# Splitting the weight loads of an eight-core macaron kernel between two DMA queues

## The chip, the cores and the metric

The kernel runs on one Trainium2 chip as one program on 8 cores. Each core works on its own sequence of 4096 tokens and does not talk to the others. The time of an execution is the device time of the slowest core, in microseconds (us). Five engines work side by side on a core: TensorE (PE, matmuls, with its weight loads as PEld), VectorE (DVE), ScalarE (ACT), GpSimd (POOL) and SyncE (SP). Each runs its own instructions in their written order, and they meet through semaphores. A DMA is an instruction of the engine that issues it: if it waits for a semaphore, everything behind it on that engine waits too.

## The reference, cut to what matters

```python
x = x + 0.5 * ffn0(layernorm(x), W1, b1, W2, b2, scale)       # 1024 -> 4096 -> 1024, gelu, plus a low-rank term
x = x + attention(layernorm(x), c_attn_w, c_proj_w)           # one head of 1024, rope, causal, T = 4096
x = x + 0.5 * ffn0(layernorm(x), W1, b1, W2, b2, scale)
x = x + 0.5 * ffn1(layernorm(x), w_freq_real, w_freq_imag)    # real(ifft(fft(x) @ w)) + bias
x = x + mamba(layernorm(x), W_in, conv_w, ..., W_out, W_nl)   # 1024 -> 4232, conv of 16, state scan, -> 1024 -> 1024
x = x + 0.5 * ffn1(layernorm(x), w_freq_real, w_freq_imag)
# x: (8, 4096, 1024) float32, one batch entry for each core
```

## The kernel before

The activations live transposed in HBM (`x_cur`, 1024 x 4096, float32). All big weights are cast once at the start from float32 to bf16 copies in HBM, by DMAs of the GpSimd queue. The phases then run one after the other: `phase_ffn0`, `phase_attn`, `phase_ffn0` again, `phase_mkM`, `phase_ffn1`, `phase_mamba`, `phase_ffn1`. Inside a phase the tokens are taken in four blocks of 1024 (in `phase_ffn1` eight of 512), each as two halves of 512, which is one PSUM bank of a matmul's output.

There is no scheduler. `Rec.emit` writes each instruction on the list of its engine, with the semaphore waits it needs, and the engine runs its list in the order in which the Python code emitted it. `Buf.load(eng, ...)` emits a load on the queue of `eng`, waits for the mark that the last user of the buffer set, and counts on a semaphore named after the buffer, with a "g" behind it for GpSimd.

Weights are streamed through four buffers of 128 x 2048 bf16: `wa`, `wb`, `wc`, `wd`. Every loop over output tiles alternates between two of them (in the second feed-forward product between the pairs wa+wc and wb+wd), so that one is loaded while the other is used. All of these loads are issued by GpSimd, whose queue carries nearly nothing else in those loops. The loops are:

- `phase_ffn0`, first product (matmuls L558, closing matmul L566): 32 tiles `ht`, 18 matmuls each, weights `w1t_bf` of 256 KB; buffers wa and wb in turn. ScalarE evicts (L577). SyncE issues nothing inside this loop.
- `phase_ffn0`, second product (L640, then L647 and the closing L654): 8 tiles `ot`, 2 halves of 34 matmuls, two loads of 512 KB per tile: wa and wc for even `ot`, wb and wd for odd. For each half SyncE loads a piece of `x_cur` into `xr`, VectorE adds the product to it (L669), and SyncE stores it. So the list of SyncE reads, for each tile: load half 0, store half 0 (waits for VectorE), load half 1, store half 1 (waits for VectorE).
- `phase_attn`, q and k (L703, L711): 16 steps for a block, each with a low and a high group of 9 matmuls. The low group's weights come into wa or wc, those of the high group into wb or wd. VectorE applies the rotation (L760 to L781), its result lies in the upper half of `wc`, and SyncE stores it and loads the next cosines.
- `phase_attn`, v (L703 and L711 again): 8 weight tiles of 2 steps, wa and wb in turn; each step ends in a transpose (L808), an eviction (L816) and a store by SyncE.
- `phase_attn`, output projection (L1035, L1042): 8 tiles of 2 halves, wa and wb in turn, `xr` loaded, added to (L1057) and stored as in the second product.
- `phase_mamba`: input projection (L1260, 34 tiles, wa and wb), convolution (L1312; its loads from `conv_hbm` into wa and wb are issued by SyncE already), output projection (L1707, wa and wb, no SyncE work in the loop), and `w_nl` (L1760 to L1772, wc and wd, with `xr` loaded, used in L1786 and L1793 and stored).

The pattern of the loops in which SyncE works, from the second product:

```python
for ot in range(8):
    wbuf = ("wa", "wc") if ot % 2 == 0 else ("wb", "wd")
    # the two loads of 512 KB stand here in the order of the code
    for half in range(2):
        # 34 matmuls, the last is gl
        xv = bufres[xrb].load("sync", ...)            # piece of x_cur
        sm = r.emit("vector", ..., wait=[gl, xv])     # L669
        stm = r.dma("sync", ..., xrb, wait=[sm])      # store to x_cur
```

Of the kernel before, what the change touches and what calls it, by code (L numbers as in the profile page):

```python
# [184 lines left out]
def build_program(phases=ALL_PHASES, debug_out=(), mamba_tc=4, dram_out=()):  # L185
# [62 lines left out]
    with es:  # L248
        sb = {}
# [53 lines left out]
        for i in range(8):  # L303
            psum[i] = es.enter_context(nc.psum_tensor(f"p{i}", [128, 512], F32))

        bankres = {i: Res() for i in range(8)}
        bufres = {n: Buf(r, n) for n in (
            "wa", "wb", "wc", "wd", "xt", "xlt", "big0", "big1", "xsq",
# [149 lines left out]
        def phase_ffn0():  # L458
# [48 lines left out]
            for tb in range(4):  # L507
# [40 lines left out]
                for ht in range(32):  # L548
                    wbuf = "wa" if ht % 2 == 0 else "wb"
                    wm = bufres[wbuf].load(  # L550
                        "gpsimd", sb[wbuf][:, 0:1024].rearrange("p (k m) -> p k m", k=8),
                        wbf["w1t"].rearrange("(k p) m -> p k m", p=128)
                        [:, :, ht * 128:(ht + 1) * 128], wait=INIT + [castm["w1t"]])
                    for half in range(2):
                        bk = (ht * 2 + half) % 4
                        for kch in range(8):
                            r.emit("tensor", lambda h, kch=kch, half=half, bk=bk,
                                   wbuf=wbuf: h.matmul(  # L558
                                psum[bk][:, :],
                                sb[wbuf][:, kch * 128:(kch + 1) * 128],  # L560
                                sb["xlt"][:, kch * 1024 + half * 512:
                                          kch * 1024 + half * 512 + 512],
                                start=(kch == 0), stop=False),
                                wait=([wm, bankres[bk].wait()] if kch == 0 else []) +
                                     ([ln0, ln1] if (kch == 0 and ht == 0) else []))
                        gl = r.emit("tensor", lambda h, ht=ht, half=half, bk=bk: h.matmul(  # L566
                            psum[bk][:, :],
                            sb["evs"][0:1, (ht // 8) * 1024 + (ht % 8) * 128:
                                      (ht // 8) * 1024 + (ht % 8) * 128 + 128],
                            sb["urow"][0:1, (ht // 8) * 1024 + half * 512:  # L570
                                       (ht // 8) * 1024 + half * 512 + 512],
                            start=False, stop=True),
                            wait=[urm, lora[0]] if ht == 0 and half == 0 else (),
                            inc=("mm", 1))
                        w1last = gl
                        hm = r.emit("scalar", lambda h, ht=ht, half=half, bk=bk:
                                    h.activation(  # L577
                            out=sb["hsb"][:, ht * 1024 + half * 512:
                                          ht * 1024 + half * 512 + 512],
                            in_=psum[bk][:, :], func=AF.Gelu,  # L580
                            bias=sb["b1_pp"][:, ht:ht + 1]),
                            wait=[gl] + ([bufres["hsb"].wait()] if ht == 0 and half == 0 else []))
                        bankres[bk].set(hm)
                    bufres[wbuf].set(w1last)
# [38 lines left out]
                for ot in range(8):  # L623
                    wbuf = ("wa", "wc") if ot % 2 == 0 else ("wb", "wd")
                    wms = []
                    for gi, wb_ in enumerate(wbuf):
                        wms.append(bufres[wb_].load(
                            "gpsimd",
                            sb[wb_][:, 0:2048].rearrange("p (k m) -> p k m", k=16),
                            wbf["w2t"].rearrange("(k p) m -> p k m", p=128)  # L630
                            [:, gi * 16:(gi + 1) * 16, ot * 128:(ot + 1) * 128],
                            wait=INIT + [castm["w2t"]]))
                    ip = ot // 2
                    qh = ot % 2
                    for half in range(2):
                        bk = (ot * 2 + half) % 4
                        for kch in range(32):
                            wb_ = wbuf[kch // 16]
# [54 lines left out]
        def phase_attn():  # L693
            XS0, XS1 = 0, 512
            for tb in range(4 if "A" in ATTN_PARTS else 0):
# [20 lines left out]

                def wload(mt, wbuf):
                    return bufres[wbuf].load(
                        "gpsimd",
                        sb[wbuf][:, 0:1024].rearrange("p (k m) -> p k m", k=8),  # L720
                        wbf["wqkvt"].rearrange("(k p) m -> p k m", p=128)
                        [:, :, mt * 128:(mt + 1) * 128], wait=INIT + [castm["wqkvt"]])
# [294 lines left out]
            for tb in range(4 if "C" in ATTN_PARTS else 0):  # L1017
# [5 lines left out]
                for ot in range(8):  # L1023
                    wbuf = "wa" if ot % 2 == 0 else "wb"
                    wm = bufres[wbuf].load(
                        "gpsimd",
                        sb[wbuf][:, 0:1024].rearrange("p (k m) -> p k m", k=8),
                        wbf["wprojt"].rearrange("(k p) m -> p k m", p=128)
                        [:, :, ot * 128:(ot + 1) * 128], wait=INIT + [castm["wprojt"]])
# [150 lines left out]
        def phase_mamba():  # L1180
# [52 lines left out]
            for tc in range(mamba_tc):  # L1233
# [13 lines left out]
                for mt in range(34):  # L1247
                    mw = 128 if mt < 33 else 8
                    wbuf = "wa" if mt % 2 == 0 else "wb"
                    wm = bufres[wbuf].load(  # L1250
                        "gpsimd",
                        sb[wbuf][:, 0:8 * mw].rearrange("p (k m) -> p k m", k=8),
                        wbf["w_in"].rearrange("(k p) m -> p k m", p=128)
                        [:, :, mt * 128:mt * 128 + mw], wait=INIT + [castm["w_in"]])
# [441 lines left out]
                for ot in range(8):  # L1696
                    wbuf = "wa" if ot % 2 == 0 else "wb"
                    wm = bufres[wbuf].load(
                        "gpsimd",
                        sb[wbuf][:, 0:2048].rearrange("p (k m) -> p k m", k=16),  # L1700
                        wbf["w_out"].rearrange("(k p) m -> p k m", p=128)
                        [:, :, ot * 128:(ot + 1) * 128], wait=INIT + [castm["w_out"]])
# [45 lines left out]
                for ot in range(8):  # L1748
                    wbuf = "wc" if ot % 2 == 0 else "wd"
                    wm = bufres[wbuf].load(  # L1750
                        "gpsimd",
                        sb[wbuf][:, 0:1024].rearrange("p (k m) -> p k m", k=8),
                        wbf["w_nl"].rearrange("(k p) m -> p k m", p=128)
                        [:, :, ot * 128:(ot + 1) * 128], wait=INIT + [castm["w_nl"]])
# [117 lines left out]
        if "attn" in phases:  # L1872
            phase_attn()
# [46 lines left out]
```

How the kernel before makes its waits and increments, by code:

```python
            def run(h):  # L132
                for (eng, fn, waits, inc) in self.items:
                    if eng != engname:
                        continue
                    for (s, v) in waits:
                        h.wait_ge(sems[s], v)
                    ins = fn(h)
                    if inc is not None:
                        ins.then_inc(sems[inc[0]], inc[1])
```

## Time and profile before

| what | value |
|---|---|
| runs | 13188.95 and 13359.64 us, median 13274.29 us |
| the profiled execution | 13235.9 us |
| span of its slowest core (core 2) | 13234.3 us |
| spans of the 8 cores | 13133.3 to 13234.3 us |
| mean granted TensorE clock of the cores | 0.761 to 0.772 of full speed |
| PE busy (share of the span) | 7756.4 us (59%) |
| DVE, ACT, POOL busy | 17%, 15%, 6% |

The busy time of PE is that of matmuls whose ends are modelled: they overlap, and eight matmuls of 512 columns that are listed at 379 ns each take 1.90 us together. So a busy sum says less than the distance between starts. "Idle before" counts only the time in which an engine stood still, and "<-" names what ended it. SPq is the queue of SyncE; a DMA's row gives the time in which it is issued, and "to landing" the time from issue until its semaphore is there.

### The profile page before, as it was taken

The page shows a single profiled execution, that of the slowest core. Times are in us where ns is not written, and L with a number is a line of the kernel's source. Part 1 is how long each engine was busy: PE and PEld are TensorE (multiplying, and loading weights), DVE is VectorE, ACT ScalarE, POOL GpSimd, SP SyncE. Part 2 cuts the span into 40 slices and gives each one's busy share as a digit, 9 for nine tenths or more (in the row PEclk, how much of TensorE's full clock was granted, in tenths as well). Part 3 has the DMA queues.
Part 4 walks back from the last instruction along what each step waited for, and adds up shares of the span by engine and source line. Part 5 has one row for each costly group of instructions (what it writes and reads, how often), then busy time and mean ns, then how long its engine had stood idle before and what let it go on. Part 6 is the DMA issues. An engine that isn't in the chain of part 4 may idle for free.

```text
span 13234.3 us, 96655 instructions; the slowest of 8 cores (13133.3 to 13234.3 us)
## 1 busy us (share of the span) xinstructions
PE 7756.4 (59%) x27930; PEld 2984.1 (23%) x28400; DVE 2247.5 (17%) x4331; ACT 1990.1 (15%) x3102; POOL 756.2 (6%) x899
## 2 busy tenths in 40 slices
PE   0379876555445555498778452855764675575453
PEld 0023222111111221132223110332232233133111
DVE  0010112222100001101110123023113113202221
ACT  0111110000122221011110000212112111121200
POOL 0011110000000000011110000000000100000000
PEclk9899987777777777699889776856765775795676
DMA  9633223222333334332223312201200210220113
GB/s 128 81 81 83 66 62 84 59 62 64 89 100 107 110 102 126 96 83 65 64 76 111 91 52 62 52 1 32 60 20 6 71 35 5 55 52 5 53 51 95
DMA packets 717426, 893.10 MB, mean 67 GB/s; under 512 B 314528, under 2 KB 507488, under 8 KB 714856
## 3 DMA queue, kind: packets, MB, share of 16 engines
q1 hardware_dynamic: 636208, 591.76, 16.0%
q0 software_dynamic: 75520, 284.64, 10.7%
q10 hardware_dynamic: 5200, 10.49, 0.2%
q8 instruction: 260, 4.26, 0.1%
q14 instruction: 238, 1.95, 0.1%
HBM read 785.27 MB, written 232.14 MB: 77 GB/s over the span
## 4 chain that ended last, share of the span: by engine, by line
PE 50%; DMA 17%; DVE 13%; issue 7%; ACT 6%; another core or an unknown queue 4%; SPq 1%; DVEq 1%; ACTq 0%; POOLq 0%
PE p L640 7%; PE p L558 6%; DMA sb_big<-kf_hbm 4%; DMA sb_xt<-x_cur 4%; PE p L1312 4%; PE p L1260 4%; PE p L373 3%; DMA sb_xr<-x_cur 3%; PE p L1533 3%; PE p L389 3%; PE p L955 2%; PE p L894 2%; PE p L1835 2%; DVE sb_xsq L432 2%
## 5 line engine op out<-in xcount | busy, mean ns | idle before, releaser
L373 PE MATMUL p<-sb_xt,sb_ones_colf 128*1 128x512 f32 x768 | 439.0, 736 | 1528.3 <-DMA sb_xt<-x_cur 1528.3
L385 ACT ACTIVATE sb_xsq<-sb_xt 128x512 f32<-128x512 f32 x384 | 241.6, 629 | 3720.8 <-DMA sb_xt<-x_cur 3214.2
L894 PE MATMUL p<-sb_big,sb_wc 128*128 128x512 bf16 x1123 | 406.7, 532 | 574.1 <-DMA sb_big<-kf_hbm 569.0
L373 PEld LDWEIGHTS p<-sb_xt,sb_ones_colf 128*1 128x1 f32 x768 | 71.3, 96 | 1889.1 <-issue 1889.1
L558 PE MATMUL p<-sb_xlt,sb_wa 128*128 128x512 bf16 x2000 | 489.3, 384 | 9.9 <-issue 3.3
L558 PE MATMUL p<-sb_xlt,sb_wb 128*128 128x512 bf16 x2000 | 479.7, 379 | 23.8 <-DMA sb_wb<-w1t_bf 13.3
L669 DVE SCALAR_TENSOR_TENSOR sb_xr<-p,sb_xr 128x512 f32<-128x512 f32 x128 | 88.5, 691 | 2358.9 <-PE p L654 1440.2
L577 ACT ACTIVATE sb_hsb<-p,sb_b_pp 128x512 bf16<-128x512 f32 x512 | 351.7, 687 | 769.6 <-PE p L566 769.5
L397 DVE TENSOR_SCALAR sb_stat<-p 1x512 f32<-1x512 f32 x48 | 32.6, 679 | 2372.2 <-PE p L389 2372.2
L955 PE MATMUL p<-sb_hsb,sb_wd 128*128 128x512 bf16 x1119 | 325.0, 438 | 149.5 <-ACT sb_wd L948 147.6
L1533 PE MATMUL p<-sb_xsq,sb_scr 64*128 64x128 f32 x1024 | 398.8, 491 | 20.7 <-DVE sb_xsq L1515 2.7
L1835 PE MATMUL p<-sb_xlt,sb_hsb 128*128 128x512 bf16 x992 | 269.1, 416 | 214.2 <-DVE sb_xlt L437 213.0
L389 PE MATMUL p<-sb_xsq,sb_ones_colf 128*1 128x512 f32 x768 | 362.0, 592 | 10.1 <-ACT sb_xsq L385 0.3
L1260 PE MATMUL p<-sb_xlt,sb_wa 128*128 128x512 bf16 x1068 | 284.9, 425 | 71.7 <-DVE sb_usb L1238 53.1
L894 PEld LDWEIGHTS p<-sb_big,sb_wc 128*128 128x128 bf16 x1152 | 138.5, 126 | 827.3 <-issue 795.1
L432 DVE TENSOR_TENSOR sb_xsq<-sb_xt,p 128x512 f32<-128x512 f32 x384 | 264.0, 687 | 231.2 <-PE p L426 195.3
L1509 PE MATMUL p<-sb_urow,sb_ones_rowb 1*64 1x128 bf16 x256 | 72.1, 282 | 391.5 <-ACT sb_wd L1492 391.5
L1260 PE MATMUL p<-sb_xlt,sb_wb 128*128 128x512 bf16 (+1 forms) x1064 | 276.5, 416 | 22.4 <-DMA sb_wb<-w_in_bf 9.4
L422 PE MATMUL p<-sb_stat,sb_ones_rowf 1*128 1x512 f32 x96 | 97.9, 1121 | 311.0 <-DVE sb_stat L419 311.0
L1533 PEld LDWEIGHTS p<-sb_xsq,sb_scr 64*128 64x128 f32 x1024 | 255.4, 309 | 91.3 <-issue 59.7
L437 DVE TENSOR_TENSOR sb_xlt<-sb_xsq,p 128x512 bf16<-128x512 f32 x384 | 263.8, 687 | 41.9 <-DVE sb_xsq L432 2.3
L1312 PE MATMUL p<-sb_big,sb_wb 128*128 128x512 bf16 x1004 | 236.0, 391 | 49.5 <-ACT sb_big L1329 48.3
(258 smaller groups left out, 10191.0 us busy)
## 6 DMA issues: line engine op xcount, KB each, us to landing
sb_big<-kf_hbm SPq DMA_DIRECT2D x144, 1024.0 KB, 7.1
sb_xt<-x_cur SPq DMA_DIRECT2D x48, 2048.0 KB, 10.2
sb_xr<-x_cur SPq DMA_DIRECT2D x256, 256.0 KB, 3.6
x_cur<-sb_xr SPq DMA_DIRECT2D x256, 256.0 KB, 2.5
sb_wa<-w1t_bf POOLq DMA_DIRECT2D x128, 256.0 KB, 3.6
sb_wb<-w1t_bf POOLq DMA_DIRECT2D x128, 256.0 KB, 3.7
x_cur<-sb_big SPq DMA_DIRECT2D x16, 2048.0 KB, 7.9
sb_wa<-conv_hbm SPq DMA_DIRECT2D x36, 512.0 KB, 4.1
```

The costliest lines, as they stand in the source:

```text
L373: r.emit("tensor", lambda h, c=c, tw=tw: h.matmul(psum[6][0:1, 0:tw], sb["ones_colf"][:, 0:1], sb["xt"][:, c * tw:(c + 1) * tw], start=(c ...
L389: smm = r.emit("tensor", lambda h, c=c, tw=tw: h.matmul(psum[7][0:1, 0:tw], sb["ones_colf"][:, 0:1], sb["xsq"][:, (c % 2) * tw:(c % 2) * t ...
L432: r.emit("vector", lambda h, c=c, tw=tw: h.tensor_mul(sb["xsq"][:, 0:tw], sb["xt"][:, c * tw:(c + 1) * tw], psum[6][:, 0:tw]), wait=[bmm, ...
L558: wbuf=wbuf: h.matmul(psum[bk][:, :], sb[wbuf][:, kch * 128:(kch + 1) * 128], sb["xlt"][:, kch * 1024 + half * 512: kch * 1024 + half * 51 ...
L577: h.activation(out=sb["hsb"][:, ht * 1024 + half * 512: ht * 1024 + half * 512 + 512], in_=psum[bk][:, :], func=AF.Gelu, bias=sb["b1_pp"][ ...
L640: wb_=wb_: h.matmul(psum[bk][:, :], sb[wb_][:, (kch % 16) * 128:(kch % 16 + 1) * 128], sb["hsb"][:, kch * 1024 + half * 512: kch * 1024 + ...
L894: r.emit("tensor", lambda h, kch=kch, koff=koff, bs=bs: h.matmul(psum[bs][:, :], sb["wc"][:, kch * 128:(kch + 1) * 128], sb["big0"][:, kof ...
L955: lambda h, dh=dh, kc=kc, kb=kb, dkb=dkb: h.matmul(psum[2 + dh][:, :], sb["wd"][:, 512 + kc * 128:512 + (kc + 1) * 128], sb["hsb"][:, (kb ...
L1260: bk=bk, wbuf=wbuf, mw=mw: h.matmul(psum[bk][0:mw, :], sb[wbuf][:, kch * mw:(kch + 1) * mw], sb["xlt"][:, kch * 1024 + half * 512: kch * 1 ...
L1312: tb_=tb_, base=base, wbuf=wbuf: h.matmul(psum[bk][:, :], sb[wbuf][:, k * 128:(k + 1) * 128], tb_[:, base + th * 512 + k: base + th * 512 ...
L1533: cl=cl: h.matmul(psum[bk][:, cl:cl + 128], sb["hts"][0:64, hd * 256 + pc * 128: hd * 256 + pc * 128 + 128], sb["xsq"][0:64, 0:128], start ...
L1835: xl_base=xl_base: h.matmul(psum[bk][:, :], sb["hsb"][:, kch * 1024 + mt * 128: kch * 1024 + (mt + 1) * 128], sb["xlt"][:, xl_base + kch * ...
```

## The change

A small function chooses the queue by the buffer's name. Loads into wa and wc stay with GpSimd, loads into wb and wd go to SyncE. It is used at all seven places where a weight tile is loaded in a loop; buffers, sizes, waits and the place of each load in the code stay as they were.

```diff
+        def weng(b):
+            return "gpsimd" if b in ("wa", "wc") else "sync"
...
 # phase_ffn0, first product
                     wm = bufres[wbuf].load(
-                        "gpsimd", sb[wbuf][:, 0:1024].rearrange("p (k m) -> p k m", k=8),
+                        weng(wbuf), sb[wbuf][:, 0:1024].rearrange("p (k m) -> p k m", k=8),
...
 # phase_ffn0, second product
                     for gi, wb_ in enumerate(wbuf):
                         wms.append(bufres[wb_].load(
-                            "gpsimd",
+                            weng(wb_),
...
 # wload() of phase_attn (q, k and v), the output projection of phase_attn, and in
 # phase_mamba the input projection, w_out and w_nl, each alike
-                        "gpsimd",
+                        weng(wbuf),
```

The loads of `phase_mkM` and the convolution's name their queue themselves and are not touched. A load into wb or wd now stands on SyncE's list at the place where the code emits it: in the second product, the loads of an odd tile come right behind the store of the second half of the even tile before it.

## Rows read from the trace of the kernel before

**Rows 1.** The page: span, and the chain that ended last, by engine.

```profile
span 13234.3 us, 96655 instructions; the slowest of 8 cores (13133.3 to 13234.3 us)
...
PE 50%; DMA 17%; DVE 13%; issue 7%; ACT 6%; another core or an unknown queue 4%; SPq 1%; DVEq 1%; ACTq 0%; POOLq 0%
```

**Rows 2.** Groups of PE by line: busy, mean ns | idle before <-releasers.

```profile
L558 PE MATMUL p<-sb_xlt,sb_wb 128*128 128x512 bf16 x2000 | 479.7, 379 | 23.8 <-DMA sb_wb<-w1t_bf 13.3 <-issue 3.3 <-ACT sb_hsb L577 1.7
...
L1260 PE MATMUL p<-sb_xlt,sb_wb 128*128 128x512 bf16 (+1 forms) x1064 | 276.5, 416 | 22.4 <-DMA sb_wb<-w_in_bf 9.4 <-ACT sb_big L1280 4.5 <-issue 3.3
...
L640 PE MATMUL p<-sb_hsb,sb_wb 128*128 128x512 bf16 x1000 | 231.1, 385 | 3.9 <-issue 3.9
...
L703 PE MATMUL p<-sb_xlt,sb_wc 128*128 128x512 bf16 x252 | 87.0, 504 | 229.0 <-DMA sb_wc<-wqkvt_bf 228.8
```

**Rows 3.** Windows: us, PE, PEld, DVE, ACT, POOL busy, clock, DMA share, GB/s.

```profile
780.00:890.00 110.00, 108.95 (x487) 46.16 (x497) 10.37 (x15) 0.00 (x0) 14.63 (x13) 1.00 0.54 132
...
8250.00:9330.00 1080.00, 676.62 (x2387) 307.86 (x2419) 227.15 (x516) 205.43 (x301) 50.39 (x58) 0.66 0.14 34
```

**Rows 4.** Waits of SyncE's queue: total us, times, longest.

```profile
SPq L137 <- DVE sb_xr L669: 837.1, 128, 9.8
```

**Rows 5.** Timeline, second product, tiles 0 to 1: start, us, engine, line, [idle before].

```profile
787.57 3.63 PE L640 MATMUL p<-sb_hsb,sb_wb 128*128 128x512 bf16 x16
787.88 0.69 DVE L669 SCALAR_TENSOR_TENSOR sb_xr<-p,sb_xr 128x512 f32<-128x512 f32 x1 [6.85 <-PE p L654]
788.18 1.15 POOL L127 DMA_DIRECT2D sb_wa<-w2t_bf  x1 [35.71 <-PE p L654]
788.65 0.32 SPq L127 DMA_DIRECT2D x_cur<-sb_xr  x1
789.12 0.32 SPq L127 DMA_DIRECT2D sb_xr<-x_cur  x1
789.32 1.15 POOL L127 DMA_DIRECT2D sb_wc<-w2t_bf  x1
...
796.23 0.69 DVE L669 SCALAR_TENSOR_TENSOR sb_xr<-p,sb_xr 128x512 f32<-128x512 f32 x1 [7.65 <-DMA sb_xr<-x_cur]
```

**Rows 6.** DMA issues: queue, count, KB each, median us to landing.

```profile
sb_xr<-x_cur SPq DMA_DIRECT2D x256, 256.0 KB, 3.6
...
sb_wa<-conv_hbm SPq DMA_DIRECT2D x36, 512.0 KB, 4.1
...
sb_wb<-w2t_bf POOLq DMA_DIRECT2D x32, 512.0 KB, 7.4
```

**Rows 7.** DMA queues, 8450 to 8650 us: packets, MB, share of 16 engines.

```profile
q1 hardware_dynamic: 35152, 8.98, 20.2%
```

**Rows 8.** Timeline inside the first product's loop.

```profile
701.62 0.88 POOL L127 DMA_DIRECT2D sb_wa<-w1t_bf  x1 [3.50 <-PE p L566]
...
705.50 1.89 PE L558 MATMUL p<-sb_xlt,sb_wa 128*128 128x512 bf16 x7
```

**Rows 9.** Timeline, q and k: matmuls behind idle time.

```profile
2226.83 3.57 PE L703 MATMUL p<-sb_xlt,sb_wc 128*128 128x512 bf16 x8 [14.59 <-DMA sb_wc<-wqkvt_bf]
...
2230.66 1.90 PE L703 MATMUL p<-sb_xlt,sb_wd 128*128 128x512 bf16 x7
...
2243.40 3.57 PE L703 MATMUL p<-sb_xlt,sb_wa 128*128 128x512 bf16 x8 [6.22 <-DVE sb_xsq L775]
2244.12 0.37 SPq L127 DMA_DIRECT2D qf_hbm<-sb_wc  x1
```

**Rows 10.** Timeline, v: the store's issue and the next weight tile.

```profile
2375.73 22.15 SPq L127 DMA_DIRECT2D vt_hbm<-sb_wd  x6
2375.91 3.57 PE L703 MATMUL p<-sb_xlt,sb_wb 128*128 128x512 bf16 x8 [1.00 <-ACT sb_wd L816]
```

**Rows 11.** Idle time before VectorE's 64 adds L1057, by releaser (tile sb_xr).

```profile
  DMA sb_xr<-x_cur: 230.8, 52
  PE p L1042: 94.6, 12
```

**Rows 12.** Waits, w_nl: total us, times, longest.

```profile
DVE sb_xsq L1786 <- DMA sb_xr<-x_cur: 249.2, 56, 7.4
```

More of the change, by code:

```diff
@@ L1025, in phase_attn @@
                     wm = bufres[wbuf].load(
-                        "gpsimd",
+                        weng(wbuf),
                         sb[wbuf][:, 0:1024].rearrange("p (k m) -> p k m", k=8),
@@ L1250, in phase_mamba @@
                     wm = bufres[wbuf].load(
-                        "gpsimd",
+                        weng(wbuf),
                         sb[wbuf][:, 0:8 * mw].rearrange("p (k m) -> p k m", k=8),
@@ L1698, in phase_mamba @@
                     wm = bufres[wbuf].load(
-                        "gpsimd",
+                        weng(wbuf),
                         sb[wbuf][:, 0:2048].rearrange("p (k m) -> p k m", k=16),
@@ L1750, in phase_mamba @@
                     wm = bufres[wbuf].load(
-                        "gpsimd",
+                        weng(wbuf),
                         sb[wbuf][:, 0:1024].rearrange("p (k m) -> p k m", k=8),
```

## The prediction, made before the change was run

> **What bounds the kernel now.** I read the page first, for the chain of work that ended last: PE holds 50% of it, transfers 17% [rows 1]. So no one engine bounds the kernel everywhere, and a queue change has to be judged loop by loop. Then the groups by line for PE, since a changed queue can only pay where PE waits for a weight tile. The second product of the feed-forward shows no such wait: its idle time is 3.9 us over 1000 matmuls. The first product waits 13.3 us in all for wb, the input projection 9.4 us for wb. The only large weight wait is 228.8 us for wc in q and k [rows 2], and wc does not change its queue. The windows give the clock: 1.00 in the second product, 0.66 in a mamba block [rows 3]. Last I read timelines of each loop with one question: when is a wb or wd load issued now, and what would stand in front of it on SyncE's list?
>
> **Where SyncE holds a load back: the second product.** SyncE's waits for L669 count 128, for 837.1 us [rows 4]: each store waits for VectorE, which waits for the last matmul of its half. Two phases x 4 blocks x 16 halves are 128 such stores. Behind the store of half 1 of an even tile now stand the two 512 KB loads for the odd tile. Before, GpSimd issued them a whole tile ahead. So at each odd tile PE stands still from its last matmul until both loads have landed: 4 odd tiles x 4 blocks x 2 phases = 32 stalls. One of them, worked out on the clock of [rows 5]:
>
> PE went straight on at 787.57. VectorE added at 787.88, the store was issued at 788.65, the next SyncE issue came at 789.12. That slot is now wb's; wd follows 0.47 us behind, and the load of xr after it.
>
> Lower bound of the landing: the convolution's load, also on SyncE, also 512 KB in rows of 256 bytes, lands in 4.1 us [rows 6]. Its stage moved 8.98 MB in 20.2% of 200 us [rows 7], so 222 GB/s while busy, and a second 512 KB costs 2.4 us more. 789.12 + 4.1 + 2.4 = 795.6, PE goes on at 795.7: a stall of 8.1 us.
>
> Upper bound: GpSimd issues wa and wc of the tile after next at 788.18 and 789.32, as the same last matmul frees them. These two land 7.4 us after issue at the median [rows 6] and the second is over near 797.7 in this block. If SyncE's 1 MB gets the engines only behind them, it needs 1 MB / 222 GB/s = 4.7 us more, less 0.9 us as the xr load no longer lies between: about 801.5, a stall of 13.9 us.
>
> Which of the two? The load of xr issued at 789.12 set VectorE free only at 796.23 [rows 5], 7.0 us after issue, where its median is 3.6 [rows 6]. So GpSimd's pair does hold up a SyncE load issued a microsecond later. I take 12.5 us. For the last odd tile of a block GpSimd has only one 256 KB load to issue (w1t), so 10 us. 24 x 12.5 + 8 x 10 = 380 us.
>
> The Trainium skill's page "DMA: Bandwidth & Descriptors", section "Rules for kernel authors", says the same against this change: loads spread over SP, ACT and GpSimd share the same 16 engines and interleave, which saves issue time and no transfer time. The row of the late xr load agrees with it; by it a stall is nearer its upper bound, 499 us here.
>
> The clock comes on top. After 14.59 us of idle time eight matmuls took 3.57 us, a level of 1.2 GHz, and the next group 1.90 us, 2.4 GHz; after 6.22 us idle they took 3.57 us again [rows 9]. The stalls are of that size, in a stage that is granted 1.00 now [rows 3]. 1.7 us each, 32 x 1.7 = 54 us. Second product: 380 + 54 = 434 us, between 313 (8.1 us each) and 499 (13.9 us each).
>
> **The other loops with SyncE work.** *v:* the load of wb for an odd weight tile comes behind the store of two steps before, at 2375.73 [rows 10], just as PE would start. A 256 KB load of SyncE lands, by taking one 512 KB's transfer in half, in 4.1 - 1.2 = 2.9 us; behind 0.4 us of issue and the store's own bytes PE starts at about 2379.6, not 2375.91: +3.7 us, and +1.7 us for the clock where PE was warm (12 of 16). 16 x 3.7 + 12 x 1.7 = 80 us; ends 46 and 88.
>
> *Output projection:* here PE runs up to four banks ahead, and VectorE's xr chain sets the pace: 64 adds after 325.4 us of idle time [rows 11], 5.1 us each. Now wb of an odd tile is issued 0.55 us after the add, lands 2.9 us later, and nine matmuls at the low clock take 4.2 us more: the next add starts 7.8 us after the last. 16 x (7.8 - 5.1) = 43 us; ends 20 (matmuls at full clock) and 59. The run-ahead that covered the weight load is what is lost.
>
> *w_nl:* the same with ten matmuls (4.8 us). VectorE waited 249.2 us in 56 waits for xr, 4.5 us each [rows 12]; its second operation starts 0.8 us later, 5.3 us. New: 0.55 + 2.9 + 0.1 + 4.8 = 8.4 us. 16 x 3.1 = 49 us; ends 20 and 60.
>
> *q and k:* wd is loaded beside wc, which waits for a store anyway and ends the 14.3 us wait (228.8 / 16), so wd costs nothing; if wc came earlier, it would be next. wb comes behind the store issued at 2244.12 [rows 9] and would land by 2247.5 to 2248.6, while the low group keeps PE busy until 2247.44: 12 x 0.7 = 8 us, ends 0 and 15.
>
> **Loops without SyncE work.** In the first product a chain sets the step: last matmul of tile n-2, 0.5 us, issue at 701.62, PE at 705.50 [rows 8], hence a few tenths of idle time. On SyncE wb lands some 0.7 us sooner, so the 13.3 us go, in the input projection the 9.4 us [rows 2]. With the small "issue" gaps that hide the same wait I allow up to 30 us, and take 23. w_out has nothing in front of wb: 0. At block starts wb comes behind the last LayerNorm load and, in the first product, behind `urow`'s; 18 matmuls of tile 0 cover that; without this cover it would be 3 us x 8. GpSimd gains free time, and nothing waits for GpSimd.
>
> **Sum.** 434 + 80 + 43 + 49 + 8 - 23 = +591 us. Against the profiled execution's 13235.9: 13827 us. The median shown is 38 us above that execution, its two runs 171 us apart, so I state 13830. Bounds: low 313 + 46 + 20 + 20 + 0 - 30 = +369, 13605; high 499 + 88 + 59 + 60 + 15 - 0 = +721, 13957.
>
> **Rivals.**
>
> *A. The transfers do not get in each other's way, and the clock does not fall* (0.12). Then a stall is 8.1 us without the 1.7: 32 x 8.1 = 259, the rest at its lower ends, +315: 13550 us. For it: the convolution's 4.1 us. Against it: the late xr load [rows 5].
> The Trainium skill, same page, section "Anatomy of one DMA — SWDGE (gpsimd) path", gives a transfer as 2.0 us + bytes / 436 GB/s. By that formula 1 MB lands in an estimated 4.4 us, a stall would be 6.0 us and the total about +250 us, 13490. The 4.1 us for 512 KB against its 3.2 us already speak against it.
>
> *B. Worse contention* (0.12). All cores reach this point at about the same time. If the 2 MB land at the mean rate of 132 GB/s of that window [rows 3], SyncE's share is there some 16 us after the first issue: stall 18 us, 24 x 5.5 us = 132 more than forecast, and some 50 us in the small loops: about +770, 14000 us.
>
> *C. The clock pays it back, not slower* (0.04). PE's half of the chain is 6617 us at a mean granted clock of 0.761. Stalls give idle time, and if the grant rose for it in the stages at 0.66, a mean of 0.761 x (1 + 591 / 6617) = 0.83 would cancel the sum; from there on it is no loss, about 13236 us. Against it: these idle times lie mostly in stages that have 1.00, and idle time there is followed by the low level [rows 9].
>
> *D. The early gain is larger* (0.04): the wc wait of 228.8 us falls too because GpSimd's queue is emptier. It waits for a store, not for GpSimd (14.59 us idle before it, the load's own 3.9 us at the end); if a third of it went, +515: 13750 us, inside the range.
>
> **Chances.** My forecast 0.68, A 0.12, B 0.12, C 0.04, D 0.04. The predicted time is that of the forecast. The range takes in its bounds and most of A and B: 13530 to 14010. This kernel's measurement can tell about 2%, 265 us, from no change. Slower by more: all but C and half of A's spread, 0.89. Within: 0.09. Faster by over 2%: 0.02, since all weight waits that PE shows come to under 270 us.
>
> **What would show it.** In the profile after: L640 with sb_wb idle some 12 us x 32 on DMA sb_wb or sb_wd<-w2t_bf (near 400 us), with sb_wa none; SyncE issuing wb 0.47 us behind the store of half 1; matmuls of 3.57 us for eight behind each stall; L703 and L1035 and L1760 idle on the wb or wd loads; L558's 13.3 us gone. I am wrong if L640's wait stays near 4 us (the loads were ahead after all), or if the stalls are there and the span is not longer (C), or if SyncE's landing of 1 MB beside GpSimd's is 6.5 us (A) or over 16 us (B).

## The result, and the profile after

| | before | after |
|---|---|---|
| median of the runs | 13278.85 us (10 runs, 13163.01 to 13469.14) | 14096.21 us (11 runs, 13919.57 to 14215.93) |
| the profiled execution | 13235.9 us | 14043.99 us |
| span and clock of core 2 | 13234.3 us, 0.761 | 13887.6 us, 0.756 |
| median span and clock, cores 0 to 3 | 13210.8 us, 0.764 | 13905.4 us, 0.757 |
| median span and clock, cores 4 to 7 | 13165.7 us, 0.771 | 14011.1 us, 0.744 |

The kernel is slower: 1.056 times the time before, 95% interval 1.049 to 1.063. Forecast were 13830 us with a range up to 14010. The direction and the places were right; the median lies 86 us above the range. In some executions of either kernel the four cores of one die run at a lower clock and longer than the others, and the ratios are made without these; the five of the eleven that are left after the change have a median of 13996.66 us, just inside the range.

The rows ahead of the prediction are of core 2, which after the change is no longer the slowest core. It is read in both traces, and there the difference is 13887.6 - 13234.3 = 653 us. What the other cores have on top, and why 653 us is probably too little, comes last.

Groups of PE by line, core 2, after. Columns as in [rows 2]; the lines stand 3 further down than before.

```profile
L561 PE MATMUL p<-sb_xlt,sb_wb 128*128 128x512 bf16 x2000 | 481.4, 380 | 8.5 <-DMA sb_wb<-w1t_bf 4.7 <-issue 1.6
...
L376 PE MATMUL p<-sb_xt,sb_ones_colf 128*1 128x512 f32 x768 | 442.6, 742 | 1436.5 <-DMA sb_xt<-x_cur 1436.5
...
L643 PE MATMUL p<-sb_hsb,sb_wb 128*128 128x512 bf16 x1000 | 298.1, 465 | 447.3 <-DMA sb_wd<-w2t_bf 444.8 <-issue 2.5
...
L643 PE MATMUL p<-sb_hsb,sb_wa 128*128 128x512 bf16 x1000 | 226.7, 379 | 3.8 <-issue 3.8
...
L706 PE MATMUL p<-sb_xlt,sb_wb 128*128 128x512 bf16 x504 | 182.8, 526 | 124.4 <-DMA sb_wb<-wqkvt_bf 105.2 <-ACT sb_wd L819 19.0
...
L1763 PE MATMUL p<-sb_xlt,sb_wd 128*128 128x512 bf16 x252 | 102.4, 579 | 198.5 <-DMA sb_wd<-w_nl_bf 198.5
...
L1038 PE MATMUL p<-sb_xlt,sb_wb 128*128 128x512 bf16 x251 | 90.0, 519 | 179.7 <-DMA sb_wb<-wprojt_bf 179.2 <-issue 0.4
```

The third row of these is the main one. PE stood 3.9 us before the wb matmuls of the second product [rows 2]; now it is 447.3 us, and 444.8 of them end with the load of wd: 32 odd tiles, 13.9 us each. The mean hides two kinds: the last odd tile of a block, 8 of them, waits 10.6 us, the other 24 wait 15.0 us (median 14.5, one of 25.2). The matmuls on wa, whose loads stayed with GpSimd, wait for nothing (3.8 us, as before). The wb matmuls are also longer, 465 ns against 385: those behind a stall run at the low clock. The same kind of wait, on the wb or wd load that now comes from SyncE, stands in v, the output projection and `w_nl`.

The timeline of the second product, tiles 0 to 1, core 2, after (start, us, engine, line, [idle before]); [rows 5] is the same place before:

```profile
793.01 0.69 DVE L672 SCALAR_TENSOR_TENSOR sb_xr<-p,sb_xr 128x512 f32<-128x512 f32 x1 [6.85 <-PE p L657]
793.30 1.15 POOL L127 DMA_DIRECT2D sb_wa<-w2t_bf  x1 [39.99 <-PE p L657]
793.77 0.32 SPq L127 DMA_DIRECT2D x_cur<-sb_xr  x1
794.40 0.37 SPq L127 DMA_DIRECT2D sb_wb<-w2t_bf  x1
794.44 1.15 POOL L127 DMA_DIRECT2D sb_wc<-w2t_bf  x1
795.02 3.53 SPq L127 DMA_DIRECT2D sb_wd<-w2t_bf  x1
...
798.70 5.94 SPq L127 DMA_DIRECT2D sb_xr<-x_cur  x1
...
807.16 4.93 PE L643 MATMUL p<-sb_hsb,sb_wb 128*128 128x512 bf16 x16 [14.39 <-DMA sb_wd<-w2t_bf]
```

SyncE stores the second half of tile 0 once VectorE's sum is there (793.77), and only then issues wb (794.40) and wd (795.02): the order in which its list is written. GpSimd asks for wa and wc of tile 2 at the same moment, 793.30 and 794.44. PE has been idle since 807.16 - 14.39 = 792.77. It starts 12.8 us after the issue of wb. The prediction said 0.47 us from the store to the first load (here 0.63) and 12.5 us of stall (here 14.39).

DMA issues of the second product, core 2, after: queue, count, KB each, median us from issue to landing.

```profile
sb_wa<-w2t_bf POOLq DMA_DIRECT2D x32, 512.0 KB, 6.9
...
sb_wc<-w2t_bf POOLq DMA_DIRECT2D x32, 512.0 KB, 9.0
...
sb_wb<-w2t_bf SPq DMA_DIRECT2D x32, 512.0 KB, 10.0
...
sb_wd<-w2t_bf SPq DMA_DIRECT2D x32, 512.0 KB, 11.6
```

GpSimd's pair, which nobody waits for, lands first; SyncE's pair, for which PE stands still, lands last, against 4.1 us for a single 512 KB load of SyncE before [rows 6]. The two queues cut the same kind of load differently. In the stretch of this stall, 793.0 to 807.2 us (queue: packets, MB, share of 16 engines):

```profile
q1 hardware_dynamic: 4416, 1.57, 60.9%
q0 software_dynamic: 288, 1.05, 34.2%
```

q0 is GpSimd's queue. It moved its 1 MB in 288 packets, most of them of some 4 KB. Of the 4416 packets of SyncE's queue most are its own 1 MB in 4096 rows of 256 bytes. The two shares add up to 95% of the 16 engines' time: in this stall the engines are full, not idle.

### The profile page after: what moved, and what is told of

Its sections match the earlier page's. It is cut to its first block, busy times and chain, and to the rows that moved or that the text cites. A ratio compares the mean times of both kernels' runs of the same rounds, so it can differ in the third digit from the quotient of the medians.

```text
span 14042.4 us, 97124 instructions; the slowest of 8 cores (13887.6 to 14042.4 us)
## 1 busy us (share of the span) xinstructions
PE 7947.0 (57%) x28400; PEld 3013.0 (21%) x28400; DVE 2247.7 (16%) x4331; ACT 1990.0 (14%) x3102; POOL 421.2 (3%) x543
## 4 chain that ended last, share of the span: by engine, by line
PE 50%; DMA 18%; DVE 12%; issue 6%; ACT 6%; another core or an unknown queue 3%; SPq 1%; DVEq 1%; ACTq 0%; POOLq 0%
PE p L643 7%; PE p L561 6%; DMA sb_xt<-x_cur 4%; DMA sb_big<-kf_hbm 4%; PE p L1315 4%; PE p L1263 3%; PE p L376 3%; PE p L1536 3%; PE p L392 3%; DMA sb_wd<-w2t_bf 3%; PE p L958 2%; DMA sb_xr<-x_cur 2%; PE p L706 2%; PE p L897 2%
## 5 line engine op out<-in xcount | busy, mean ns | idle before, releaser
L376 PE MATMUL p<-sb_xt,sb_ones_colf 128*1 128x512 f32 x768 | 444.6, 745 | 1461.7 <-DMA sb_xt<-x_cur 1461.7
L643 PE MATMUL p<-sb_hsb,sb_wb 128*128 128x512 bf16 x1024 | 316.5, 478 | 446.4 <-DMA sb_wd<-w2t_bf 446.4
L376 PEld LDWEIGHTS p<-sb_xt,sb_ones_colf 128*1 128x1 f32 x768 | 71.8, 96 | 1824.8 <-issue 1824.8
```

Of the source, the lines that this page charges most:

```text
L376: r.emit("tensor", lambda h, c=c, tw=tw: h.matmul(psum[6][0:1, 0:tw], sb["ones_colf"][:, 0:1], sb["xt"][:, c * tw:(c + 1) * tw], start=(c ...
L643: wb_=wb_: h.matmul(psum[bk][:, :], sb[wb_][:, (kch % 16) * 128:(kch % 16 + 1) * 128], sb["hsb"][:, kch * 1024 + half * 512: kch * 1024 + ...
```

## The experiments

All are read against the kernel before or after on the same chip. Numbers of a single loop are of core 2, unless another is named.

### The second product alone

```diff
 # before.py, second product only
-                            "gpsimd",
+                            weng(wb_),
```

> Only the second product of the feed-forward loads wb and wd through SyncE, all other loops as before. Theory (each odd tile's loads stand behind the store of the tile before it on SyncE's list): 32 stalls of 14 us plus about 2 us of low clock, so +500 us on the kernel before, about 13750 us, PE idle before L640 with sb_wb near 445 us. Rival (the loss is spread evenly over all loops with a shared cause, such as contention for the DMA engines or the clock): under +350 us.

Measured: 13984.05 us (13797.04 to 14066.81) against 13447.85 for the kernel before (13 runs, 13208.91 to 13577.16), 1.051 times, interval 1.039 to 1.063. The group of the odd tiles:

```profile
L643 PE MATMUL p<-sb_hsb,sb_wb 128*128 128x512 bf16 x1024 | 327.1, 491 | 440.5 <-DMA sb_wd<-w2t_bf 440.5
```

13.8 us each, with the input projection, q, k, v and the rest as before. So the stalls need nothing but this one place. How much of the whole loss it brings, the two ratios can't say, as their intervals overlap; by the terms for core 2 below it is about 510 us of 740. The clocks of its profiled execution were 0.731 to 0.741, lower than those of the whole change, so its total isn't to be subtracted from the other's to the microsecond.

### All but the second product

```diff
 # after.py, second product only
-                            weng(wb_),
+                            "gpsimd",
```

> All loops of the change except the second product, which stays on GpSimd. Theory: the small loops have the rest, v 80 to 120, w_nl 118, output projection 66, less 20 to 90 us of gains: +150 to +220 us on the kernel before. If the forecast's sizes held it would be +157. Rival (the clock of the whole kernel falls because of the change, wherever it is made): this and the run with the second product alone add up to clearly less than the whole change's +5.6%.

Measured: 13632.98 us (13403.04 to 13689.61) against the same 13447.85; there is no ratio with an interval for it. Its profiled execution, 13403.04 us, has even clocks:

```profile
die 0 (median of its cores): 13371.3 us, clock 0.767
die 1 (median of its cores): 13382.2 us, clock 0.765
```

Core 2 took 13381.1 us, 147 more than before, at a clock that is a little higher (0.766, 0.761 before). On core 2 q, k and v, from their first matmul to the last L703, took 124.5 us longer, and the output projection, by its matmuls, 67.7 longer; what lies before the first q was 15 us shorter, the stretch from the output projection to the end of the second feed-forward 31.5. The forecast's terms without the second product make 80 + 43 + 49 + 8 - 23 = 157. That the total comes so near is partly luck: these loops cost more than was said, and other stretches were shorter than was said. The wb matmuls of the second product (L643) had no idle time. The rival is out: 5.1% for the second product alone and 1.4% by the medians here are not less than 5.6%.

### The same queues, each load one tile earlier

```diff
 # after.py, second product; v, the output projection and w_nl alike
+                w2load(0)
                 for ot in range(8):
-                    wms = []
-                    ...  # loads of tile ot
+                    if ot < 7:
+                        w2load(ot + 1)
+                    wms = w2pre[ot]
```

> The whole change, but in the second product, v, the output projection and w_nl each weight tile's load is emitted one tile earlier, ahead of the tile's own xr loads and stores. Queues, sizes and bytes stay those of the change. Theory (the place on SyncE's list is the cause): all stalls go, within 1% of the kernel before, PE idle before L640 with sb_wb under 30 us. Rival (loads on SyncE are slow or collide with GpSimd's, or the clock falls): at least +250 us stay.

Measured: 13497.68 us (13345.03 to 13577.85) against 13447.85. There is no ratio with an interval; the medians stand as 1.004. Everything is on the queues that the change gives it; the load of an odd tile merely stands ahead of the two stores of the tile before it. Core 6 (its die at clock 0.773, as the kernel before has it at 0.771):

```profile
L651 PE MATMUL p<-sb_hsb,sb_wb 128*128 128x512 bf16 x1000 | 226.7, 379 | 7.2 <-issue 3.8 <-DMA sb_wd<-w2t_bf 3.4
...
die 1 (median of its cores): 13146.1 us, clock 0.773
```

Of the 446.4 us of idle time that this core had there after the change, 7.2 are left, and the matmuls are back at 379 ns. The die needed 13146.1 us, 13165.7 before. The collision is gone as well: on this core SyncE issues wb at 800.66 and 830.85, GpSimd its wa at 784.47 and 814.66, a tile apart, and SyncE's pair lands in 4.9 and 6.7 us. So this run shows that the place makes the stall, and not what the collision adds to it. The expectation that all stalls go was too wide: PE still waited 107.8 us for wb in the output projection and 115.6 us for wd in `w_nl`, where one tile earlier is still behind a store that waits for VectorE. The other die of this execution had 13315.4 us at 0.753, and core 2 on it waited 0.4 us in the second product; more on that below.

### The other way out: ScalarE's queue

```diff
 # before.py, second product only
+        def weng(b):
+            return "gpsimd" if b in ("wa", "wc") else "scalar"
```

> Second product only, wb and wd loaded through ScalarE's queue, at the same place in the code. ScalarE has nothing else to do in that loop, so nothing stands in front of the loads; it is a hardware queue like SyncE's. Theory: within 1% of the kernel before, no stall at odd tiles. Rival (hardware queue with rows of 256 bytes, issued beside GpSimd's pair, is too slow by itself): stalls of several us per odd tile stay, +100 us or more.

Measured: 13444.15 us (13295.62 to 13583.0) against 13447.85; by the ratio 1.011 times before, interval 1.0005 to 1.021. A loss of up to 2% isn't excluded, and no row of the second product shows where it would come from.

```profile
L643 PE MATMUL p<-sb_hsb,sb_wb 128*128 128x512 bf16 x1024 | 245.0, 395 | 2.3 <-DMA sb_wd<-w2t_bf 2.3
```

ScalarE has no work in this loop that waits for VectorE. Same bytes, same rows, same moment in the code as in the first experiment, and no stall. With the one before it this shows the cause: it isn't the kind of queue and isn't the split, but the place on a list behind a store that waits for VectorE. Here too the two pairs are a tile apart (ScalarE's wb at 799.45, GpSimd's wa at 784.81 and 815.00). The late place thus does two things: it takes the lead away, and it puts the odd tile's loads at the very moment when GpSimd's start.

### How much of a stall is contention: all four loads on SyncE

```diff
 # before.py, second product only
-                            "gpsimd",
+                            "sync",
```

> Second product only: all four buffers are loaded through SyncE, the rest as before. Now every tile's pair of loads stands behind the store of the tile before it, and GpSimd moves nothing beside it: 64 stalls (8 of them at tile 0, where other work covers the loads, so 56). Theory that GpSimd's 1 MB in the same moment is what lengthened a stall from the forecast's lower bound of 8.1 us to 13.9: about 8 to 9 us each here, wd landing 6 to 7 us after issue instead of 11.6, SyncE free again after issuing wd in under 1 us. Rival (SyncE's own queue is slow with 4096 rows of 256 bytes in flight): still 12 us or more each, and the issue of wd still takes 3.5 us.

Measured: 14087.91 us (2 runs) against 13399.02 (7 runs, 13261.8 to 13462.04), 1.057 times, interval 1.042 to 1.072. Now nothing of GpSimd runs beside the loads. Groups, landings and one tile, core 2 (lines as before the change):

```profile
L640 PE MATMUL p<-sb_hsb,sb_wb 128*128 128x512 bf16 x1024 | 320.7, 483 | 303.1 <-DMA sb_wd<-w2t_bf 303.1
...
L640 PE MATMUL p<-sb_hsb,sb_wa 128*128 128x512 bf16 x1024 | 315.5, 477 | 315.3 <-DMA sb_wc<-w2t_bf 315.3
```

```profile
sb_wb<-w2t_bf SPq DMA_DIRECT2D x32, 512.0 KB, 5.0
...
sb_wd<-w2t_bf SPq DMA_DIRECT2D x32, 512.0 KB, 6.6
```

```profile
832.14 0.32 SPq L127 DMA_DIRECT2D x_cur<-sb_xr  x1
...
833.22 0.38 SPq L127 DMA_DIRECT2D sb_wb<-w2t_bf  x1
833.86 2.17 SPq L127 DMA_DIRECT2D sb_wd<-w2t_bf  x1
...
836.18 2.27 SPq L127 DMA_DIRECT2D sb_xr<-x_cur  x1
...
841.18 6.29 PE L640 MATMUL p<-sb_hsb,sb_wb 128*128 128x512 bf16 x16 [10.07 <-DMA sb_wd<-w2t_bf]
```

Twice as many stalls, each shorter: 303.1 / 32 = 9.5 and 315.3 / 32 = 9.9 us. Both means hold the edges of the blocks: 12.3 us for the first tile of a block, 10.5 for the last. The 24 odd tiles between waited 9.1 us, where the whole change has 15.0. So 5.9 us of such a stall are contention with GpSimd's pair and 9.1 are there without it. The prediction's lower bound for an undisturbed stall was 8.1. The even tile that opens a block stalled too (12.94 us in the block around 811 us), 64 stalls and not 56, and the issue of wd still took 2.17 us, where under 1 was expected.

### Rows of 4 KB instead of 256 bytes

```diff
 # the change in the second product, and for wb and wd
+                            wbf["w2t"].rearrange("(b p q) m -> b p (q m)", p=128, q=2)
+                            [2 * (ot // 2) + gi]
```

> Second product only split as in the change, but the loads into wb and wd read rows of 4 KB that lie together (the kernel thus multiplies by other numbers from w2t in the odd tiles and its output is not the reference's; bytes, queue and place of the loads are those of the change). GpSimd's loads are as before. Theory (bytes and GpSimd's pair make the stall, the place makes it exposed): stall down only by the faster moving, 11 to 13 us each. Rival (the many small rows make SyncE's loads lose against GpSimd's): stall 8 to 9 us, issue of wd under 1 us.

Measured: 13810.49 us (2 runs) against 13399.02, 1.036 times, interval 1.021 to 1.051.

```profile
L646 PE MATMUL p<-sb_hsb,sb_wb 128*128 128x512 bf16 x1024 | 301.1, 460 | 377.1 <-DMA sb_wd<-w2t_bf 377.1
```

```profile
sb_wb<-w2t_bf SPq DMA_DIRECT2D x32, 512.0 KB, 6.8
...
sb_wd<-w2t_bf SPq DMA_DIRECT2D x32, 512.0 KB, 9.6
```

```profile
824.52 0.35 SPq L127 DMA_DIRECT2D sb_wd<-w2t_bf  x1
825.45 0.33 SPq L127 DMA_DIRECT2D sb_xr<-x_cur  x1
```

377.1 / 32 = 11.8 us: long rows save 2.1 us of a stall and leave most of it (12.7 us for the 24 tiles that had 15.0). wb lands 3.2 us sooner, but PE waits for wd as well. The issue of wd takes 0.35 us here against 3.53, and the issue of xr behind it 0.33 against 5.94, so 3.2 us less of issue for wd went with 2.0 us less until it landed. Small rows are a part of the size, not the cause. But they bear on who loses: here SyncE's weights came in 4 KB pieces like GpSimd's, and the pairs shared about evenly, SyncE's landing in 6.8 and 9.6 us and GpSimd's, slower than beside the small rows, in 7.5 and 10.4. That the engines take turns by packet would fit both runs; none tests it by itself.

### Move the waiting stores instead

The opposite of the change: weights stay with GpSimd, and the stores that wait for VectorE leave SyncE.

```diff
 # before.py: second product, output projection, w_nl
-                        stm = r.dma("sync",
+                        stm = r.dma("scalar",
```

> The kernel before, weights all on GpSimd, but the stores of xr (second product, output projection, w_nl) go through ScalarE's queue, so that SyncE's next load of xr no longer stands behind a store that waits for VectorE. Theory (what waits in front on a queue sets these loops): the 64 adds of the output projection and the 64 of w_nl come some 2 us closer each, -150 to -300 us, ratio about 0.98. Rival (the loops are bound by the transfers themselves): within 0.5% of before.

> The kernel before with only the stores of xr on ScalarE's queue, once more beside the run with early loads, to have both against the same runs of before. Theory: ratio 0.975 to 0.985. Rival (the first run's gain was the chip's spread): 0.99 or more.

Measured, first time: 13111.28 us (6 runs, 12911.9 to 13213.8) against 13399.02; second time, the same kernel: 13199.9 us (5 runs, 12901.06 to 13444.58) against 13472.32 (13399.67 to 13636.83). There is no ratio with an interval for either; the medians stand as 0.979 and 0.980. The 64 adds of the output projection span 276 us (346.1 before), those of `w_nl` in one block 64.2 us (92.5 before): the xr load no longer waits behind a store that waits for the sum before.

### The wait for wc

```diff
 # on top of the one before: the lower half of wc, loaded by itself
+                            wait=INIT + [castm["wqkvt"], wclo[0]])
...
+                            wclo[0] = glo
```

The load of q and k's weights into the lower half of `wc` waits only for the matmuls that read that half, no longer for the store of the upper half.

> As the run with the stores on ScalarE's queue, and in q and k the weight load into the lower half of wc waits only for the matmuls that read that half, no longer for the store of the upper half. Theory: most of PE's 16 waits of 14.3 us before L703 with sb_wc go, -150 to -250 us more than with the stores alone, ratio to before about 0.965. Rival (VectorE's rotation, 4.8 us a step, sets q and k): PE's wait turns into one for VectorE's banks and under -100 us come.

Measured: 13061.04 us (5 runs, 12953.14 to 13122.62) against 13399.02, 0.979 times, interval 0.971 to 0.987.

```profile
L703 PE MATMUL p<-sb_xlt,sb_wc 128*128 128x512 bf16 x256 | 87.8, 505 | 109.0 <-DVE sb_xsq L784 109.0
```

Of the 228.8 us on the load of wc [rows 2] none is left, but 109.0 us on VectorE's rotation stand in their place: half of the wait only had another name. The medians of this kernel and of the one with the stores alone are 50 us apart, less than either spreads, so the 150 to 250 us expected did not come and the rival was right. This is the fastest kernel for which an interval stands.

### The whole change, early loads and moved stores together

```diff
 # on top of the one with each load one tile earlier
-                        stm = r.dma("sync",
+                        stm = r.dma("scalar",
```

> The whole change with the loads emitted one tile earlier, and the stores of xr through ScalarE's queue. SyncE's list then holds no store that waits for VectorE in the second product, the output projection and w_nl. Theory (only what stands in front on the list costs, the queue as such does not): as fast as the kernel with the stores moved and all weights on GpSimd, about 0.98 of before; PE's waits for sb_wb before L1035 and sb_wd before L1760, 108 and 116 us with early loads alone, fall under 40 us each. Rival (weights on SyncE cost by themselves, in issue time or against xr's loads): at least 1% slower than with all weights on GpSimd.

Measured: 13220.05 us (5 runs, 13035.46 to 13407.84) against 13472.32, and 13199.9 for the kernel that only moves the stores. Two rows of core 6:

```profile
L1794 PE MATMUL p<-sb_xlt,sb_wd 128*128 128x512 bf16 x256 | 78.3, 461 | 34.6 <-DMA sb_wd<-w_nl_bf 23.2 <-DVE sb_xsq L1820 11.5
...
L1060 PE MATMUL p<-sb_xlt,sb_wb 128*128 128x512 bf16 x256 | 75.2, 447 | 37.8 <-DMA sb_wb<-wprojt_bf 27.7 <-DVE sb_xr L1082 10.2
```

With the waiting stores gone from its list, SyncE delivers the odd tiles nearly in time, and the split of the weights over two queues shows neither gain nor loss: 20 us between medians that each spread over 370 us and more. Dies at the same clock agree better: 12857.3 us at 0.779 here, 12861.9 us at 0.780 for the kernel that only moves the stores.

## Why the prediction was right or wrong

**The cause: right.** The prediction put an odd tile's loads behind a store that waits for VectorE, with PE out of work when they are issued. The stall appears with that order alone (second product alone), and goes when the loads are earlier on the same list or on a list without such a store. This is shown.

**The size, by its terms.** For core 2, us:

| term | forecast | measured |
|---|---|---|
| second product, stalls | 380 | 443 (447.3 - 3.9) |
| second product, clock behind a stall | 54 | 67 (298.1 - 231.1) |
| v | 80 | 93 (345.9 against 253.1 us from first to last transpose, 4 blocks) |
| output projection | 43 | 50 (396.2 - 346.1, the 64 adds) |
| `w_nl` | 49 | 53 (407.3 against 354.5 us, the adds of 4 blocks) |
| q and k | 8 | 33 (717.1 against 684.5 us from the first q to the first transpose of v, 4 blocks) |
| gains | -23 | no clear one, see below |

*The step that failed* is the size of the second product's stall, the largest term. It was forecast at 12.5 us on 24 tiles, between bounds of 8.1 and 13.9, and at 10 us on the last odd tile of each of the 8 blocks. The 8 came out at 10.6. The 24, which load beside GpSimd's pair, came out at 15.0 us (median 14.5), above the upper bound. The lower bound was too low: without GpSimd's pair the same tiles still wait 9.1 us. It took 4.1 us for a 512 KB load and 2.4 for the second, 6.5 us from the issue of wb; in the run with all loads on SyncE wd was issued 0.64 us behind wb and landed in 6.6, together 7.2. The upper bound let GpSimd's pair finish as in the kernel before and then gave SyncE's 1 MB the engines alone. But GpSimd's pair is slowed too: its second load landed at 794.44 + 9.6 = 804.0, 11.3 us after PE's last matmul, where the bound had 10.1. And 12.5 was a choice between these two; no row showed how four loads at once share the engines.

The other costs were each a little short, q and k most (8 for 33), and no run looked into that one further. The clock behind a stall is 2.1 us a time and not 1.7, since more than eight matmuls can fall to the low level: those of the last odd tile of the first block, behind 11.23 us of idle time:

```profile
944.20 6.36 PE L643 MATMUL p<-sb_hsb,sb_wb 128*128 128x512 bf16 x16 [11.23 <-DMA sb_wd<-w2t_bf]
```

Sixteen matmuls in 6.36 us against 3.63 in [rows 5]. All costs together are 739 us, forecast 614.

*The gains.* The first product's wait for wb went from 13.3 to 4.7 us as said, but that for wa rose from 2.5 to 9.5: a small gain turned round to the other buffer, and its eight blocks together took as long as before (1204.4 us, 1205.5 before). The input projection's blocks took 562.8 us against 595.9. But they took 571.7 in the run that changes the second product alone, and core 2 before the change ran them at 425 and 416 ns a matmul, where cores 0, 4 and 6 of the same execution had 379 to 390: most of this is core 2's clock and not the change.

*A fall that is no gain.* PE's wait for the LayerNorm's loads, L373, now L376, fell from 1528.3 to 1436.5 us. 73 of these 92 us stand at the five LayerNorms that follow the output projection and `w_nl`. One of them, before and after:

```profile
9307.91 50.16 SPq L127 DMA_DIRECT2D sb_xt<-x_cur  x2
9317.44 9.92 PE L373 MATMUL p<-sb_xt,sb_ones_colf 128*1 128x512 f32 x16 [27.91 <-DMA sb_xt<-x_cur]
```

```profile
9944.88 49.23 SPq L127 DMA_DIRECT2D sb_xt<-x_cur  x2
9954.62 8.48 PE L376 MATMUL p<-sb_xt,sb_ones_colf 128*1 128x512 f32 x16 [13.56 <-DMA sb_xt<-x_cur]
```

From SyncE's issue to PE's start it is 9.5 us before and 9.7 after. PE's idle time is shorter only because PE no longer runs ahead of VectorE's adds and so stops later. The same time now stands in its waits for wb and wd. Idle time by itself is no measure of what a stage costs; the distance between the same two instructions is.

On core 2 the costs are 739 us and its span grew by 653. The forecast was +591, so it was 62 us short there, and that is less than its terms were off: they were 125 short in cost, and the shorter stretches that made up for 86 us, 33 of them in the input projection, were not foreseen, so that the total came so near is partly luck.

**The slowest core.** The time of a run is that of the slowest core, and core 6 went from 13175.1 to 14042.4 us, +867. In the two profiled executions PE's idle time grew on all eight cores by 582 to 699 us. Its busy time changed by -26 to +33 us on cores 0 to 3 and grew by 220 to 237 on cores 4 to 7, whose clock went from 0.771 to 0.744 (core 6: 624 us idle, 235 busy). Of a lower mean clock a part only follows from the stalls. Windows over the first feed-forward stage, core 2, before and after:

```profile
560.00:2180.00 1620.00, 1281.19 (x4997) 461.79 (x5089) 161.04 (x244) 262.88 (x387) 186.31 (x192) 0.90 0.29 74
```

```profile
560.00:2430.00 1870.00, 1323.19 (x4999) 471.64 (x5091) 163.86 (x247) 264.31 (x392) 93.17 (x96) 0.85 0.27 64
```

The columns end in clock, DMA share and GB/s. The 250 us that were added carry a mean of (1870 x 0.85 - 1620 x 0.90) / 250 = 0.53, within some 0.07 as the clocks are rounded. For cores 4 to 7 that makes (0.771 x 13166 + 0.53 x 845) / 14011 = 0.756, and they show 0.744. By the spans of the two dies (106 us for 0.013) a thousandth is worth some 8 us, so the 0.012 below it are an estimated 100 us. For cores 0 to 3 it makes (0.764 x 13211 + 0.53 x 695) / 13905 = 0.752, and they show 0.757: by the same measure an estimated 40 us the other way. So 653 us on core 2 is probably too little for the change and 867 on core 6 too much; the ratio, 1.056, makes some 740 us of the time before.

Whether the low clock of cores 4 to 7 belongs to the change stays open: a die at a lower clock stands also in kernels without stalls in the second product (13315.4 us at 0.753 in the one with early loads, beside 13146.1 at 0.773), and the kernel before spread from 13163 to 13637 us over the comparisons. What the range lacked is this spread: it was made around one execution's span, 43 us under the median of 13278.85 that ten runs gave, with bounds for the costs and none for the clock that the slowest die happens to get.

**The rivals.** *A* (no contention, +315): wrong, the contention is 5.9 us of a stall beside GpSimd's pair, and even without it a stall is 9.1 us. *B* (the four transfers share what the window had moved, 18 us each, 14000): the 24 stalls average 15.0 and one of them, 25.2 us, is above 18, so wrong by its mechanism; its total was nearest to the median of all runs, by luck. *C* (the clock pays back): the clock fell. *D* (wc's wait falls with GpSimd's load): it stood at 228.8 us [rows 2] and stands at 234.1; it waited for a store, and behind that for the rotation, as the run with half of wc freed shows.

The Trainium skill's page "DMA: Bandwidth & Descriptors", section "Rules for kernel authors", has it that queues of several engines share the same DMA engines and interleave, so that spreading loads saves no transfer time. The landings here agree: 10.0 and 11.6 us beside GpSimd's pair, 5.0 and 6.6 us without. Its section "Anatomy of one DMA — SWDGE (gpsimd) path" has a formula for GpSimd's path that would give an estimated 3.2 us for 512 KB and 4.4 for 1 MB. GpSimd's own 512 KB loads for `w_out` landed in 5.5 (wa) and 5.8 us (wb) before the change, and SyncE's pair with nothing of GpSimd beside it in 5.0 and 6.6 us with an issue 0.64 us apart. Both are well above it, and the measurement decides.

## What to carry to other kernels

Before moving a load to another engine's queue, write down what stands in front of it on that engine's list and what that waits for: a load behind a store of results has no lead over the compute that makes them, however early its buffer is free. Then ask what else starts at the moment to which it is put off: here it was GpSimd's pair, and that was 5.9 of 15.0 us. If it must stand there, emit it a step earlier or take a queue with nothing waiting on it; and if a queue is crowded, move the stores that wait, not the loads that somebody will wait for (medians 0.979 and 0.980 times before here). Leave room in the range for the clock of the slowest cores as well as for the costs.

## What the runs showed of the hardware that was not expected

- Issuing a DMA can hold SyncE for long. With its own pair of loads in rows of 256 bytes and GpSimd's pair under way the issue of wd took 3.53 us and the next, xr, 5.94 us; with SyncE's pair alone 2.17 and 2.27 us; with SyncE's rows at 4 KB 0.35 and 0.33 us, with GpSimd's pair beside them. GpSimd's issues of 512 KB took 1.15 us with either row length of SyncE's.
- The same load is cut differently by the two queues: in the stall at 793 us SyncE's queue took 4416 packets for 1.57 MB, 4096 of the rows being of 256 bytes, GpSimd's 288 for its 1.05 MB in rows of the same length.
- Two pairs of loads issued within 1.8 us of each other did not share evenly where their packets differed so: 6.9 and 9.0 us on GpSimd's queue, 10.0 and 11.6 on SyncE's. With rows of 4 KB on SyncE's it was 7.5 and 10.4 against 6.8 and 9.6.
- The mean granted clock of the two dies can lie far apart in one execution: 0.727 and 0.779 in the one of the whole change with early loads and moved stores, with 13346.8 and 12857.3 us; 0.753 and 0.773 in that with early loads alone, with 13315.4 and 13146.1.
